# Two mixture-of-experts layers computed in two sides of the PSUM partitions

### What does this kernel compute?

```python
E, K = (16, 4)
I_MOE, I_SH = (176, 704)
logits = h @ router_w.T
probs = jax.nn.softmax(logits.astype(jnp.float32), axis=-1)
top_vals, top_idx = jax.lax.top_k(probs, K)
top_vals = top_vals / jnp.maximum(top_vals.sum(-1, keepdims=True), 1e-09)
comb = jnp.zeros((N, E), h.dtype).at[jnp.arange(N)[:, None], top_idx].add(top_vals)
g = jnp.einsum('nh,ehi->eni', h, w_gate)
u = jnp.einsum('nh,ehi->eni', h, w_up)
y = jnp.einsum('eni,eih->enh', jax.nn.silu(g) * u, w_down)
routed = jnp.einsum('enh,ne->nh', y, comb)
shared = jax.nn.silu(h @ sh_gate) * (h @ sh_up) @ sh_down
sg = jax.nn.sigmoid(h @ sh_gate_w)
return (routed + sg * shared).reshape(orig)
```

### What was edited?

In L1 and L3 the experts are put in two sides. Side 0 holds experts 0 to 7 and half of the shared units, side 1 the rest. The tokens stand twice in the PSUM bank, on partitions 0 to 55 for side 0 and on 64 to 119 for side 1; h is padded with zeros to 64 columns, so that all 128 partitions are written. A batch is still four chunks of weights, but two of each side, so the bank is 256 wide. SiLU, product and weighting run once on 128 partitions and 256 columns; a transpose turns 128x128 and gives both sides' parts. The two sides' down matmuls add into partitions 0 to 55 and 64 to 119, and VectorE adds both to x at the end. The router's logits, the ranks and the gates are computed on both sides, and three copies give each side its own gates. The weights are packed in the new order on the host.

```diff
+    if SIDED[tag]:
+        e //= 2
...
+    given = core.ex_side_gates[:, 0:E // 2 + 1] if sides == 2 else gates
+    rows = [slice(p * SIDE, p * SIDE + S) for p in range(sides)]
+    full_rows = [slice(p * SIDE, (p + 1) * SIDE) for p in range(sides)] if sides == 2 else rows
+    TW = 128 if sides == 2 else S
...
+        if sides == 2:
+            for p, half in zip(full_rows, (slice(0, E // 2), slice(E // 2, E))):
+                link(dve.tensor_copy(given[p, 0:E // 2], gates[p, half]))
+            link(dve.tensor_copy(given[:, E // 2:E // 2 + 1], gates[:, E:G]))
...
-        dve.tensor_tensor(core.x[:, :], psy, core.x[:, :], ALU.add).then_inc(sig["ex_added"].sem, 1)
+        for p in psy[1:]:
+            link(dve.tensor_tensor(core.x[:, :], p, core.x[:, :], ALU.add))
+        dve.tensor_tensor(core.x[:, :], psy[0], core.x[:, :], ALU.add).then_inc(sig["ex_added"].sem, 1)
...
         for k in range(KC):
-            last = pe.matmul(logits, core.hT[:, k, :], rw[:, k, :], start=(k == 0), stop=(k == KC - 1))
+            for p in full_rows:
+                last = pe.matmul(core.ps[p, 2, 256:256 + ER], own_hT[:, k, :], rw[:, k, :], start=(k == 0), stop=(k == KC - 1))
...
-            n = batches[j][1]
+            n = batches[j][1] // sides
...
             for k in range(KC):
-                last = pe.matmul(gate(n), hT[:, k, :], wt[:, 0:n, k * 128:(k + 1) * 128], start=(k == 0), stop=(k == KC - 1))
+                for i, p in enumerate(full_rows):
+                    last = pe.matmul(gate(n, p), hT[:, k, :], wt[:, i * n:(i + 1) * n, k * 128:(k + 1) * 128],
+                                     start=(k == 0), stop=(k == KC - 1))
...
             for c in range(n):
-                last = pe.transpose(core.ps[:, 2, c * S:(c + 1) * S], act_[:, j % ACTS, c * 128:(c + 1) * 128],
-                                    core.ident[0:S, 0:S])
+                last = pe.transpose(core.ps[:, 2, c * TW:(c + 1) * TW], act_[:, j % ACTS, c * 128:(c + 1) * 128],
+                                    core.ident[0:R, 0:R])
...
             for c in range(n):
-                wt = core.ex_wd[:, c, :] if low else w[j][:, c, HID:HID + D]
-                last = pe.matmul(psy, aT[:, j % TURNS, c * S:(c + 1) * S], wt, start=(c0 + c == 0),
-                                 stop=(c0 + c == chunks_of(tag) - 1))
+                for i in range(sides):
+                    wt = core.ex_wd[:, c, :] if low else w[j][:, i * n + c, HID:HID + D]
+                    at_c = c * TW + i * SIDE
+                    last = pe.matmul(psy[i], aT[:, j % TURNS, at_c:at_c + S], wt, start=(c0 + c == 0),
+                                     stop=(c0 + c == chunks_of(tag) // sides - 1))
```

More of the change, by code:

```diff
@@ L173, in open_core @@
     core.hn = sb("h_tok", [S, D], F32)
-    core.hT = sb("h_dim", [128, KC, S], F32)
+    core.hT64 = sb("h_dim", [128, KC, SIDE], F32)
+    core.hT = core.hT64[:, :, 0:S]
     core.ident = sb("ident", [128, 128], F32)
@@ L206, in stage_start @@
     nc, dram, stage = core.nc, core.dram, Stage()
-    sig = use(core, {"x_loaded": 16, "ident_loaded": 16, "consts_loaded": 32, "zeroed": 3, "mask_loaded": 16,
+    sig = use(core, {"x_loaded": 16, "ident_loaded": 16, "consts_loaded": 32, "zeroed": 4, "mask_loaded": 16,
                      "ctx_loaded": 16, "ctx_rows_loaded": 32})
@@ L231, in _ @@
         dve.memset(core.ones_b[:, :], 1.0).then_inc(sig["zeroed"].sem, 1)
+        dve.memset(core.hT64[:, :, S:SIDE], 0.0).then_inc(sig["zeroed"].sem, 1)
         dve.wait_ge(sig["ident_loaded"].sem, 16)
@@ L240, in _ @@
         pe.wait_ge(sig["ident_loaded"].sem, 16)
-        pe.wait_ge(sig["zeroed"].sem, 3)
+        pe.wait_ge(sig["zeroed"].sem, 4)
     core.x_ready = sig["x_loaded"], 16
@@ L381 @@
 BATCH = 4
+SIDE = 64
+SIDED = {"L0": False, "L1": True, "L2": False, "L3": True}
 def chunks_of(tag):
@@ L437, in stage_experts @@
     E, top, _, _ = EXPERTS[tag]
+    sides = 2 if SIDED[tag] else 1
+    R = 128 if sides == 2 else S
     gated, shared, weighing = GATED[tag], SHARED[tag], WEIGHING[tag]
@@ L450, in stage_experts @@
     at = beside.clock(ROUTER + 2 * nb)
[L451 to L455, removed]
+    lg, sh, es, rank = core.ex_lg[0:R, 0:ER], core.ex_sh[0:R, 0:ER], core.ex_es[0:R, 0:E], core.ex_rank[0:R, 0:E]
+    over, same = core.ex_over[0:R, 0:E, 0:E], core.ex_same[0:R, 0:E, 0:E]
+    mx, norm, es1 = (c[0:R, :] for c in core.ex_columns)
+    gates = core.ex_gates[0:R, 0:G]
+    given = core.ex_side_gates[:, 0:E // 2 + 1] if sides == 2 else gates
+    sg, act_, aT = core.ex_sg[0:R], core.ex_act[0:R], core.ex_aT
+    rows = [slice(p * SIDE, p * SIDE + S) for p in range(sides)]
+    full_rows = [slice(p * SIDE, (p + 1) * SIDE) for p in range(sides)] if sides == 2 else rows
+    TW = 128 if sides == 2 else S
     hid = core.ex_hid_low if low else act_
     SG, ACTS, TURNS = sg.shape[1], act_.shape[1], aT.shape[1]
[L459 to L463, removed]
+    gate = lambda n, p=slice(0, R): core.ps[p, 0, 0:n * 128]
+    up = lambda n, p=slice(0, R): core.ps[p, 1, 0:n * 128]
+    turned = lambda n: core.ps[:, 2, 0:n * TW]
+    logits = core.ps[0:R, 2, 256:256 + ER]
+    psy = [core.ps[p, core.sum_bank, 0:D] for p in rows]
     @stage.vector
@@ L480, in weighted @@
         def weighted(j):
-            c0, n = batches[j]
+            c0, n = (c // sides for c in batches[j])
             src = hid[:, j % ACTS, :] if gated else sg[:, j % SG, :]
@@ L489, in weighted @@
                 if m == 1:
-                    ins = dve.tensor_scalar(dst[:, a:b], src[:, a:b], gates[:, e:e + 1], None, ALU.mult)
+                    ins = dve.tensor_scalar(dst[:, a:b], src[:, a:b], given[:, e:e + 1], None, ALU.mult)
                 else:
                     split = lambda ap: ap[:, a:b].rearrange("p (e u) -> p e u", e=m)
-                    ins = dve.tensor_tensor(split(dst), split(src), spread(gates[:, e:e + m], 2, (b - a) // m), ALU.mult)
+                    ins = dve.tensor_tensor(split(dst), split(src), spread(given[:, e:e + m], 2, (b - a) // m), ALU.mult)
             ins.then_inc(sig["ex_act"].sem, 1)
@@ L514, in _ @@
         link(dve.tensor_tensor(same[:, :, :], other, mine, ALU.is_equal))
-        link(dve.tensor_tensor(same[:, :, :], same[:, :, :], tri[:, :, :], ALU.mult))
+        link(dve.tensor_tensor(same[:, :, :], same[:, :, :], tri[0:R, :, :], ALU.mult))
         link(dve.tensor_tensor(over[:, :, :], over[:, :, :], same[:, :, :], ALU.add))
@@ L577, in out @@
                 act.wait_ge(sig["ex_down"].sem, sig["ex_down"].at(j - TURNS + 1))
-            act.activation(aT[:, j % TURNS, 0:n * S], turned(n), ACT.Copy).then_inc(sig["ex_out"].sem, 1)
+            act.activation(aT[:, j % TURNS, 0:n * TW], turned(n), ACT.Copy).then_inc(sig["ex_out"].sem, 1)
         beside.upto("scalar", act, at(2))
@@ L597, in _ @@
         pe.wait_ge(h_ready.sem, h_ready.at(1))
+        own_hT = core.hT64 if sides == 2 else core.hT
         for k in range(KC):
-            last = pe.matmul(logits, core.hT[:, k, :], rw[:, k, :], start=(k == 0), stop=(k == KC - 1))
+            for p in full_rows:
+                last = pe.matmul(core.ps[p, 2, 256:256 + ER], own_hT[:, k, :], rw[:, k, :], start=(k == 0), stop=(k == KC - 1))
         last.then_inc(sig["ex_logits"].sem, 1)
         def hidden(j):
-            n = batches[j][1]
+            n = batches[j][1] // sides
             pe.wait_ge(signal(core, f"{tag}_weights_loaded{j}").sem, 16)
@@ L606, in hidden @@
                 pe.wait_ge(sig["ex_cast"].sem, sig["ex_cast"].at(2))
-            wt, hT = (core.ex_wb, core.ex_hTb) if low else (w[j], core.hT)
+            wt, hT = (core.ex_wb, core.ex_hTb) if low else (w[j], own_hT)
             if j:
@@ L616, in hidden @@
                 for k in range(KC):
-                    last = pe.matmul(up(n), hT[:, k, :], wt[:, 0:n, (KC + k) * 128:(KC + k + 1) * 128], start=(k == 0),
-                                     stop=(k == KC - 1))
+                    for i, p in enumerate(full_rows):
+                        last = pe.matmul(up(n, p), hT[:, k, :], wt[:, i * n:(i + 1) * n, (KC + k) * 128:(KC + k + 1) * 128],
+                                         start=(k == 0), stop=(k == KC - 1))
                 last.then_inc(sig["ex_up"].sem, 1)
         def turn(j):
-            n = batches[j][1]
+            n = batches[j][1] // sides
             pe.wait_ge(sig["ex_act"].sem, sig["ex_act"].at(j + 1))
@@ L2145, in open_experts @@
     several = max(len(batches_of(tag)) for tag in tags) > 1
[L2146 to L2151, removed]
+    sided = any(SIDED[tag] for tag in tags)
+    R, wide, TW = (128, BATCH // 2 * 128, BATCH // 2 * 128) if sided else (S, BATCH * 128, BATCH * S)
+    core.ex_lg, core.ex_sh, core.ex_es, core.ex_rank = sb("lg", [R, G]), sb("sh", [R, G]), sb("es", [R, E]), sb("rank", [R, E])
+    core.ex_over, core.ex_same = sb("over", [R, E, E]), sb("same", [R, E, E])
+    core.ex_columns = [sb(n, [R, 1]) for n in ("mx", "norm", "es1")]
```

(16 more changed lines are left out.)

### What did one profiled run look like?

One profiled execution on the slowest core, in us unless ns is written; L12 is line 12 of the kernel. 1 busy time (PEld: TensorE's weight loads), 2 busy tenths in 40 slices (PEclk: granted clock), 3 DMA queues, 4 the chain that ended last, 5 costly groups with the idle time before them and its releaser, 6 DMA issues. The chain is left out here.

```text
span 649.8 us, 9842 instructions; the slowest of 8 cores (634.8 to 649.8 us)
## 1 busy us (share of the span) xinstructions
PE 546.5 (84%) x3489; PEld 363.1 (56%) x3489; DVE 469.5 (72%) x898; ACT 305.7 (47%) x498; POOL 190.2 (29%) x109
## 2 busy tenths in 40 slices
PE   2897899999988999177789589888599867999798
PEld 2365555555565666125566466667377524788434
DVE  3579967865499999598999649996476645885041
ACT  1235342432234454207888749999246464443021
POOL 0334524222245655268783000000132261000000
PEclk9899999999999999666989959998699985899879
DMA  8946445986246776646899988000500204920000
GB/s 234 295 162 175 115 126 138 316 235 218 68 128 175 209 196 172 168 126 172 222 270 262 245 231 271 3 1 2 183 24 1 67 0 148 332 91 0 1 1 4
DMA packets 69401, 93.94 MB, mean 145 GB/s; under 512 B 6188, under 2 KB 54763, under 8 KB 69096
## 3 DMA queue, kind: packets, MB, share of 16 engines
q1 hardware_dynamic: 69352, 93.31, 49.2%
HBM read 74.04 MB, written 19.26 MB: 144 GB/s over the span
## 5 line engine op out<-in xcount | busy, mean ns | idle before, releaser
L1054 PE MATMUL kv_ps<-kv_wp,kv_cp 128*125 128x512 f32 x576 | 152.2, 411 | 13.0 <-DVE kv_cp L900 11.6
L1054 PEld LDWEIGHTS kv_ps<-kv_wp,kv_cp 128*125 128x125 f32 x576 | 104.4, 190 | 42.6 <-issue 17.3
L1343 DVE CUSTOM_DVE_ANT_0 qa_t<-qa_ps,key_scale 112x1024 f32<-112x1024 f32 x96 | 112.1, 1192 | 13.7 <-PE qa_ps L1244 13.6
L1441 ACT ACTIVATE qa_r<-qa_t,qa_bias,q_scale 112x2048 f16<-112x2048 f32 (+1 forms) x48 | 98.2, 2046 | 25.9 <-DVE qa_bias L1354 25.9
L957 POOL TENSOR_TENSOR kv_cp<-kv_ct,kv_cp 128x1000 fp32r<-128x1000 f32 x23 | 54.6, 2377 | 98.3 <-ACT kv_cp L986 98.3
L1244 PE MATMUL qa_ps<-key_int,q_block 128*112 128x512 bf16 x192 | 67.2, 439 | 14.1 <-DMA key_scale<-scales_dram 8.3
L914 DVE TENSOR_TENSOR kv_kv<-kv_ps,kv_bias 125x512 f32<-125x512 f32 x96 | 63.8, 673 | 18.8 <-PE kv_ps L1054 18.5
L1256 PEld LDWEIGHTS qa_pt<-qa_ident_h,qa_r 112*128 112x128 f16 x752 | 47.7, 104 | 40.8 <-ACT qa_r L1441 19.5
L1256 PE MATMUL qa_pt<-qa_ident_h,qa_r 112*128 112x112 f16 x752 | 57.3, 223 | 13.8 <-ACT qa_r L1441 11.3
L965 POOL TENSOR_TENSOR kv_k<-kv_kv,kv_rs 125x1024 f16<-125x1024 f32 x24 | 46.5, 1936 | 49.9 <-DVE kv_rs L937 49.9
L1273 PE MATMUL qa_pv_ps<-qa_rT,qa_vh 128*128 128x112 f16 x752 | 54.8, 220 | 4.6 <-DVE qa_rT L1368 4.5
(11 more groups left out here) (331 smaller groups left out, 892.0 us busy)
## 6 DMA issues: line engine op xcount, KB each, us to landing
kv_ct<-in_ctxT SPq DMA_DIRECT2D x24, 500.0 KB, 5.7
v_dram<-kv_kv SPq DMA_DIRECT2D x24, 448.0 KB
key_scale<-in_L1w SPq DMA_DIRECT2D x4, 1536.0 KB, 10.5
place<-v_dram SPq DMA_DIRECT2D x11, 512.0 KB, 6.4
place<-v_dram SPq DMA_DIRECT2D x7, 768.0 KB, 5.8
key_scale<-scales_dram SPq DMA_DIRECT2D x12, 437.5 KB
key_scale<-scales_dram SPq DMA_DIRECT2D x11, 448.0 KB
place<-in_L1w SPq DMA_DIRECT2D x2, 1536.0 KB, 17.8
```

The costliest lines, as they stand in the source:

```text
L1054: last = pe.matmul(self.ps[0:CH, m % KV_BANKS, :], self.cp[:, q % 2, x, k, c * CH:(c + 1) * CH], self.wp[:, y, k, :], start=((k, x, y) == ...
L1343: dve.tensor_tensor_reduce(out=t[:, piece % TSLOTS, at:at + m], in0=ps[:, n % 2, 0:m], in1=core.key_scale[0:TR, u * UNIT:u * UNIT + m], sc ...
L1441: act.activation(r[:, piece % RSLOTS, 0:m], t[:, piece % TSLOTS, 0:m], ACT.Exp, bias=bias[:, i % 2:i % 2 + 1], scale=core.q_scale[:, i:i + ...
```

### How long did it take before?

| | |
|---|---|
| time, median of 3 runs | 660.48 us (646.34 to 664.62) |
| the profiled execution's own time | 651.6 us |
| its span, slowest core (all: 634.8 to 649.8) | 649.8 us |
| TensorE busy | 546.5 us (84%) |
| VectorE busy | 469.5 us (72%) |
| ScalarE busy | 305.7 us (47%) |
| GpSimd busy | 190.2 us (29%) |
| granted TensorE clock of that core | 0.913 of full |

### What was expected?

TensorE was taken to bound both expert stages, its stream unchanged with the sides in turn. Shorter waits and fewer transposes, less added router, copy and addition work, gave net about -2 us: 657 us, range 639 to 665.

### What happened to the run time?

The kernel now needs 2.9% less time.

The median is 629.23 us (625.93 to 649.91, 4 runs) against 654.52 us of the kernel before (4 runs, 646.34 to 664.62). The ratio is 0.9706, 95% interval 0.9661 to 0.975; it is not 629.23 over 654.52, as it leaves out the executions that some cores ran in a slower state. The change makes the kernel 3% faster, some 19 us. The profiled executions show spans of 625.7 and 649.8 us on the slowest core; the median of the eight cores' spans went from 639.9 to 617.8 us, their mean from 640.7 to 616.6 us.

The account below looks back on a forecast made before the run.

Parts of the forecast that it names:

- a rival that would give 641 us: L1 and L3 experts: both sides' matmuls use different columns at once, saving 1.9 us per batch; chance 0.4.
- what bounds: L1 and L3 experts: TensorE is the bound, busy 71.5 of 72 us in L1 and almost without a gap in L3.
- VectorE's and ScalarE's savings: Expert batches: two VectorE passes and one activation each save some 0.3 us, off the path.
- the step that took the sides to run in turn: TensorE stream in both expert stages: eight instructions of 256 columns take as long as four of 512, 1.72 us.
- the likeliest case: Expert stages: the two sides' matmuls run one after the other, giving 657 us, range 639 to 665.
- The costs that were feared: Added four router instructions per stage, three small gate copies, a 0.42 us final addition; possibly unhidden weight loads, 12 us.
- a slower kernel of 672 us: Some 300 narrow instructions: doubled weight loads not hidden, 0.04 us more each, 12 us; slower given 0.07.
- The net change of about -2 us: Whole kernel: shorter waits and fewer transposes save 1 to 3 us in L1, under 1 in L3, less added work.

### Why was the prediction wrong?

The forecast was 657 us, no change within 2%, with a range that ended at 639 us. The mechanism that turned out to be the cause had a chance of 0.4, as a rival that would give 641 us. The time is 629.23 us.

**The main cause.** In the changed kernel the matmuls of the two sides run at the same time, each in its own half of TensorE's columns. With the two sides kept, but their matmuls on the same columns, the kernel took 651.84 us, 1.0014 of the time before (0.9978 to 1.0049): the 3% is this overlap. Eight gate instructions of 256 columns take 0.92 us in two halves and 1.73 us on the same columns. With down alone put back on the same columns, its weight loads as wide as ever, the time was 635.82 us and lay between the two. In both expert stages TensorE had hardly waited (0.5 us of 67.7 in L1), so the halved groups came off the end: L1's experts went from 67.7 to 52.8 us and L3's from 26.1 to 17.0 us, at full clock.

The Trainium skill's page "TensorE: Matmul & The Clock Gate" says in "Part 3: Packing small matmuls" that matmuls whose outputs start in different column groups run concurrently, and gives 2.38 times the speed for three tiles of 32 columns. This case agrees: 1.73 / 0.92 = 1.9 times for two halves in float32 with a full 128-deep contraction.

**Right: what bounds.** TensorE was read as the bound of both stages, with VectorE's and ScalarE's savings off the path. With the overlap taken away, what VectorE's and ScalarE's halved passes and the fewer transposes leave is 1.4 us in L1 (66.3 against 67.7; forecast 1 to 3) and nothing in L3 (29.4 against 28.9 us at the same clock; forecast under 1).

**Wrong: the step that took the sides to run in turn.** The forecast put eight instructions of 256 columns at the time of four of 512, 1.72 us, so that the stream on TensorE stayed as long as it was. They take 0.86 to 0.92 us. The step rested on the last batch of the kernel before, where four instructions of 256 columns take 0.86 us, half of four wide ones. That row tells what the width costs. It has only one set of columns in use and says nothing on two sides that write different partitions. No row of before could, as all its matmuls with 64 columns or fewer write from partition 0 on, and the likeliest case should not have been built on it: the start at partition 64 was the fact of the diff that mattered.

**Wrong: the size in the rival.** For the case that the two halves run at once, a pair was priced at one more weight load, 1.1 us for a group of 1.72, and so 0.6 us saved per group. Measured are 0.86 to 0.92 us per group, 0.8 saved or more: eight loads of 64 columns take 0.63 to 0.79 us and lie under the streams. A batch saved 5.72 - 3.16 = 2.6 us where 1.9 was forecast, L3 9.1 where 8 was, L1 14.9 where at most 12 was. Both stages still fell short of the groups' own gain, as waits of TensorE opened: in L1 one of 3.0 us for the first weighted values, which stand behind the gates on VectorE, and in L3 some 2.1 us in all (17.0 us with TensorE busy for 14.87).

**The costs that were feared** are small. The second final addition is 0.42 us, the three gate copies 0.5 us in all, and weight loads didn't hold back the narrow instructions, which was the way to a slower kernel of 672 us.

**The sums.** The net change of about -2 us, taken off 660.48 us, gives 658 us and not 657. Gate, up and down were read as 1.9 us each of a batch of 5.7; these are the rows' durations, whose modelled ends overlap, and by the distances of the starts each group takes 1.72 to 1.81 us and the transposes 0.38. Neither changes the verdict.

**The starting point, and luck.** The sums were taken off 660.48 us, the median of three runs. Thirteen runs of the same kernel beside the experiments have a median of 650.13 us, so both forecasts, 657 and 641 us, stood some 10 us too high from the start. The rival saved 20 us, 3% of its starting point, and 3% is what was measured. That is in part luck: its price per group was too dear, the two stages saved 24 us at full clock, and only some 19 us of it reached the time of the slowest core.

### What carries over to other kernels?

Where TensorE bounds a stage and the stationary operand has 64 columns or fewer, count the columns of the array that stand idle: two independent matmuls whose outputs lie on partitions 0 to 63 and 64 to 127 took the time of one here. The gain came from the second column half; packing two sides on the partitions to halve VectorE's and ScalarE's passes brought 1.4 us in 68 where these engines had slack. Before using a row as a price for a new form of instruction, ask whether the row has the new feature in it or only the new size.

### What did the runs show of the hardware that was not expected?

The order of the matmuls in the program made no difference that the time shows. With all of side 0 before all of side 1 the kernel took 629.81 us, a ratio of 0.9697 as against 0.9706 with the sides by turns, and eight gate instructions still took 0.92 us; only L1's experts were 0.5 us longer or more. With down kept on one set of columns, instructions of the next batch's gate started before the last down (619.23 against 619.44 us), though the program has them behind it. TensorE starts a matmul for a free column half past others that wait for the busy one. The Trainium skill's page "TensorE: Matmul & The Clock Gate" says, in "What overlaps and what doesn't", that matmuls start and end strictly in program order; here the measurement decides against it, for starts.

Going over between halves and the full array costs little. From up to the transposes on all 128 columns it is 0.96 us (613.33 to 614.29), where a gate group takes 0.86 us up to the next group on halves (615.57 to 616.43). With every matmul on the same 128 columns as the transposes the same up group took 1.72 us up to them, no longer than a gate. It is no price of the two sides either, as the kernel before paid it: its narrow up of 56 columns stands 0.96 us before the transposes, too.

```profile
641.13 1.03 PE L617 MATMUL last_ps<-last_place,h_dim 128*56 128x256 f32 x4
642.09 0.45 PE L627 MATMUL last_ps<-ident,last_ex_act 56*128 56x56 f32 x4
```

The Trainium skill's page "TensorEngine Tiling (Array Packing)", under "Key Properties", says that a change of tiling mode drains TensorE; the trace agrees in so far as such a change costs time, some 0.1 us, and does not show what TensorE does in it.
